# A graph attention layer with residual and layer norm: the mask split 768 to 256 between POOL and TensorE, results made on ScalarE

**Profile.** How to read it: one execution, slowest core, us unless ns; L and a number is a source line. 1 busy time by engine, 2 the same in 40 slices (tenths; PEclk the granted TensorE clock), 3 DMA queues, 4 the chain that set the end, 5 groups by cost and what they waited for, 6 DMA issues and landing times.

```text
span 273.6 us, 6878 instructions
## 1 busy us (share of the span) xinstructions
PE 257.2 (94%) x2580; PEld 196.2 (72%) x2580; DVE 224.5 (82%) x460; ACT 217.9 (80%) x233; POOL 227.3 (83%) x241
## 2 busy tenths in 40 slices
PE   7699999999999999999999999999999999999861
PEld 3267777777777867876787777778777867887650
DVE  1468798979979898888979798898988899788863
ACT  4598987889788987979878897879879797877640
POOL 3667587898997899888997989988998789988755
PEclk9999999999999999999999999999999999999997
DMA  5997343546285534926465452845355444101021
GB/s 146 382 364 283 133 153 120 197 122 211 89 258 166 174 98 132 284 87 193 156 193 181 138 184 81 258 166 186 97 169 168 124 153 151 38 2 41 0 80 38
DMA packets 26769, 42.39 MB, mean 155 GB/s; under 512 B 2160, under 2 KB 18544, under 8 KB 26736
## 3 DMA queue, kind: packets, MB, share of 16 engines
q1 hardware_dynamic: 26736, 41.95, 47.9%
HBM read 37.75 MB, written 4.19 MB: 153 GB/s over the span
## 4 chain that ended last, share of the span: by engine, by line
POOL 64%; issue 30%; DMA 3%; POOLq 1%; SPq 1%; DVE 0%; PE 0%
POOL mask L398 24%; POOL y_out L555 13%; POOL sloped L410 13%; POOL std_inv L544 6%; POOL x_pair L386 6%; DMA adj_in<-in_adj 3%; POOL xs L371 2%; POOLq L397 0%; SPq L569 0%; POOLq L409 0%; POOLq L48 0%; SPq L311 0%; POOLq L552 0%; SPq L566 0%; DVE fault_count L742 0%
## 5 line engine op out<-in xcount | busy, mean ns | idle before, releaser
L485 DVE SCALAR_TENSOR_TENSOR pT_lo<-ps_trans,pT_hi 128x1024 f16<-128x1024 f32 x64 | 78.2, 1222 | 34.3 <-ACT pT_hi L479 34.3
L410 POOL TENSOR_TENSOR sloped<-sloped,mask 128x512 f32<-128x512 f32 x61 | 70.7, 1159 | 31.2 <-ACT sloped L436 31.2
L424 PE MATMUL ps_edge<-hT 128*128 128x512 f16 x384 | 93.2, 378 | 2.7 <-DVE hT L362 1.3
L436 ACT ACTIVATE sloped<-ps_edge 128x1024 f32<-128x1024 f32 x64 | 65.7, 1027 | 35.2 <-PE ps_edge L429 34.3
L499 PE MATMUL ps_out<-x_pair,pT_hi 128*128 128x129 f16 x512 | 90.5, 219 | 1.4 <-DVE y L513 1.4
L502 PE MATMUL ps_out<-x_pair,pT_lo 128*128 128x129 f16 x512 | 90.6, 221 | 0.0
L501 PE MATMUL ps_out<-x_pair,pT_hi 128*128 128x128 f16 x512 | 90.4, 218 | 0.0
L448 DVE CUSTOM_DVE_ANT_0 neg_scores<-ps_edge,sloped 128x1024 f32<-128x1024 f32 x64 | 77.4, 1210 | 3.6 <-ACT sloped L436 3.6
L458 ACT ACTIVATE probs<-neg_scores,row_min 128x1024 f32<-128x1024 f32 x64 | 73.8, 1153 | 2.2 <-DVE row_min L448 1.5
L470 PEld LDWEIGHTS ps_trans<-ident,probs 128*128 128x128 f32 x512 | 58.1, 140 | 20.6 <-ACT probs L458 11.3
L470 PE MATMUL ps_trans<-ident,probs 128*128 128x128 f32 x512 | 66.9, 274 | 4.7 <-DVE pT_lo L485 4.7
(11 more groups left out here) (47 smaller groups left out, 146.0 us busy)
## 6 DMA issues: line engine op xcount, KB each, us to landing
adj_in<-in_adj SPq DMA_DIRECT2D x64, 512.0 KB, 4.0
out<-y_out SPq DMA_DIRECT2D x15, 256.0 KB, 2.5
x_raw<-in_x SPq DMA_DIRECT2D x7, 512.0 KB, 6.0
x_raw<-in_x SPq DMA_DIRECT2D x2, 256.0 KB, 3.1
out<-y_out SPq DMA_DIRECT2D x1, 192.0 KB, 2.1
a_cols<-in_a SPq DMA_DIRECT2D x4, 0.5 KB, 4.5
out<-y_out SPq DMA_DIRECT2D x1, 64.0 KB, 1.6
a<-in_a SPq DMA_DIRECT2D x1, 0.5 KB, 2.0
```

Source lines behind the costliest of these rows:

```text
L410: pool.tensor_tensor(sloped[:, g % 2, c:N], sloped[:, g % 2, c:N], mask[:, g % MASK_SLOTS, c:N], ALU.add).then_inc(masked_ready, 1)
L424: pe.matmul(z[:, c:c + BANK], hT[:, b % 2, kind, t * P:(t + 1) * P], hT[:, b % 2, m, c:c + BANK], start=(kind == 2 and m == 0), stop=(kind ...
L436: act.activation(sloped[:, g % 2, :], ps_edge[:, g % 2, :], ACT.Relu, scale=(1.0 - SLOPE) / SLOPE).then_inc(sloped_ready, 1)
L485: dve.scalar_tensor_tensor(pT_lo[:, g % 2, :], ps_trans[:, :, :].rearrange("p t d -> p (t d)"), P_SCALE, pT_hi[:, g % 2, :], op0=ALU.mult, ...
```

**Timings so far.**

- median of 3 runs: 275.44 us (275.42 to 275.71)
- profiled execution, its own time: 275.46 us
- its span in the trace: 273.6 us
- granted TensorE clock: 0.994
- PE busy: 257.2 us (94%)
- POOL busy: 227.3 us (83%)
- DVE busy: 224.5 us (82%)
- ACT busy: 217.9 us (80%)

**Task.**

```python
def _edge_scores(h, a_k):
    e = einsum('bid,bjd->bij', h * a_k[:, 0], h)
    return leaky_relu(e, negative_slope=0.2)
...
scores = where(adj == 1, e_0, NEG_INF)      # kinds 2 to 4 alike
alpha = softmax(scores, axis=-1)
out = layernorm(x + einsum('bij,bjd->bid', alpha, h), axis=-1)   # eps 1e-5
```

**Modification.** TensorE masks 256 columns instead of 512, between its second and third product, and POOL adds the mask to the other 768. The results move from POOL's `tensor_scalar` to ScalarE's `activation` with a scale and a shift; POOL makes `shift` from the mean and the inverse deviation. The epsilon comes into the variance through the spare column of `xs`, and the vector engine makes the variance for each tile by itself. The last tile's result stays on the vector engine.

```diff
-PE_MASKED = 512
+PE_MASKED = 256
...
+            def mask_part(stop):
+                pe.wait_ge(mask_ready, g + 1)
+                for c in range(0, covered, BANK):
+                    end = min(c + BANK, covered)
+                    last = pe.matmul(z[:, c:end], ident_bf[:, :], mask[:, g % MASK_SLOTS, c:end], start=False, stop=stop)
+                return last
+
+            product(2, 0, True, False)
+            product(2, 1, False, False)
+            if covered == N:
+                product(3, 0, False, False)
+                last = mask_part(True)
+            else:
+                mask_part(False)
+                last = product(3, 0, False, True)
             last.then_inc(edges_ready, 1)
...
-        def eps_parts(dve, g, count):
...
+        def variances(dve, g):
+
+            r = g % Y_SLOTS
+            dve.wait_ge(moments_ready, g + 1)
+            dve.tensor_scalar(variance[:, g:g + 1], y[:, r, D:D + 1], y[:, r, D:D + 1], mean_var[:, r, 1:2],
+                              ALU.mult, ALU.add).then_inc(variance_ready, 1)
+
+        def shifts(pool, n, g, count):
 
             rows = slice(g % Y_SLOTS, g % Y_SLOTS + count)
...
+            pool.wait_ge(variance_ready, g + count)
             pool.tensor_tensor(std_inv[:, rows], variance[:, g:g + count], power[:, 0:count], ALU.pow).then_inc(std_ready, 1)
...
+            pool.tensor_scalar(neg_mean[:, rows], mean_var[:, rows, 0], -1.0, 1.0, ALU.mult, ALU.mult).then_inc(neg_mean_ready, 1)
+            pool.wait_ge(std_ready, n + 1)
+            pool.wait_ge(neg_mean_ready, n + 1)
+            pool.tensor_tensor(shift[:, rows], neg_mean[:, rows], std_inv[:, rows], ALU.mult).then_inc(shift_ready, 1)
+
+        def normalise(act, n, g):
 
             k = g // Q % 2
...
+            act.wait_ge(shift_ready, n + 1)
             if g >= 2 * Q:
 
...
+            r = g % Y_SLOTS
+            return act.activation(y_out[:, k, g % Q, :], y[:, r, 0:D], ACT.Identity, bias=shift[:, r:r + 1],
+                                  scale=std_inv[:, r:r + 1])
...
-            pool.memset(xs[:, :, :, D:D + 1], 0.0)
+            pool.memset(xs[:, :, :, D:D + 1], EPS ** 0.5 * X_SCALE - 1.0)
...
                 if g % Q == 2 and g >= Q:
-                    inverse_std(pool, g // Q - 1, g - Q - 2, Q)
-                if g >= Q + 2:
-                    done = normalise(pool, (g - 2) // Q - 1, g - Q - 2, 1)
-                    if g % Q == 1:
-                        done.then_inc(out_ready, 1)
-            normalise(pool, QUADS - 2, G - Q - 2, 1)
-            normalise(pool, QUADS - 2, G - Q - 1, 1).then_inc(out_ready, 1)
-            inverse_std(pool, QUADS - 1, G - Q, 3)
-            normalise(pool, QUADS - 1, G - Q, 3).then_inc(out_ready, 1)
-            inverse_std(pool, QUADS, G - 1, 1)
+                    shifts(pool, g // Q - 1, g - Q - 2, Q)
+            shifts(pool, QUADS - 1, G - Q, 3)
+            inverse_std(pool, QUADS, G - 1)
...
                 if g + 2 < G:
                     exponentials(act, g + 2)
+                if g >= Q + 2:
+                    done = normalise(act, (g - 2) // Q - 1, g - Q - 2)
+                    if g % Q == 1:
+                        done.then_inc(out_ready, 1)
...
-                if g % Q == 0 and g >= Q:
-                    eps_parts(dve, g - Q, Q)
-                if g % Q == 1 and g >= Q:
-                    variances(dve, g // Q - 1, g - Q - 1, Q)
+                if g >= 2:
+                    variances(dve, g - 2)
```

More of the change, by code:

```diff
@@ L128, in gnn_layer @@
         mean_var = sb("mean_var", [P, Y_SLOTS, 2])
-        eps_part = sb("eps_part", [P, Y_SLOTS])
+        neg_mean = sb("neg_mean", [P, Y_SLOTS])
         std_inv = sb("std_inv", [P, Y_SLOTS])
+        shift = sb("shift", [P, Y_SLOTS])
         variance = sb("variance", [P, G])
@@ L171, in gnn_layer @@
         moments_ready = sem("moments_ready")
-        eps_ready = sem("eps_ready")
+        neg_mean_ready = sem("neg_mean_ready")
         variance_ready = sem("variance_ready")
         std_ready = sem("std_ready")
+        shift_ready = sem("shift_ready")
         last_out_ready = sem("last_out_ready")
@@ L420, in edges, with product @@
                 pe.wait_ge(scores_ready, g - 1)
[L421 to L430, removed]
+            rows = slice(t * P, (t + 1) * P)
+            covered = masked_on_pe(g)
+            def product(kind, m, start, stop):
+                for c in range(0, N, BANK):
+                    last = pe.matmul(z[:, c:c + BANK], hT[:, b % 2, kind, rows], hT[:, b % 2, m, c:c + BANK],
+                                     start=start, stop=stop)
+                return last
[4 more added lines that the diff above has]
+                    last = pe.matmul(z[:, c:end], ident_bf[:, :], mask[:, g % MASK_SLOTS, c:end], start=False, stop=stop)
+                return last
+            product(2, 0, True, False)
[6 more added lines that the diff above has]
+                last = product(3, 0, False, True)
             last.then_inc(edges_ready, 1)
@@ L524, in moments @@
             dve.bn_aggr(mean_var[:, g % Y_SLOTS, :], stats[:, g % Y_SLOTS, :]).then_inc(moments_ready, 1)
-        def eps_parts(dve, g, count):
-            rows = slice(g % Y_SLOTS, g % Y_SLOTS + count)
[L529 to L538, removed]
@@ L540, in inverse_std @@
-        def inverse_std(pool, n, g, count):
-            rows = slice(g % Y_SLOTS, g % Y_SLOTS + count)
-            pool.wait_ge(variance_ready, n + 1)
-            pool.tensor_tensor(std_inv[:, rows], variance[:, g:g + count], power[:, 0:count], ALU.pow).then_inc(std_ready, 1)
-        def normalise(eng, n, g, count):
+        def variances(dve, g):
[3 more added lines that the diff above has]
+                              ALU.mult, ALU.add).then_inc(variance_ready, 1)
@@ L548, in normalise @@
+        def normalise(act, n, g):
             k = g // Q % 2
-            eng.wait_ge(std_ready, n + 1)
+            act.wait_ge(shift_ready, n + 1)
             if g >= 2 * Q:
[L552 to L556, removed]
@@ L557, in normalise, with inverse_std @@
-            return last
+                act.wait_ge(out_stored[k], 16 * (g // (2 * Q)))
+            r = g % Y_SLOTS
+            return act.activation(y_out[:, k, g % Q, :], y[:, r, 0:D], ACT.Identity, bias=shift[:, r:r + 1],
+                                  scale=std_inv[:, r:r + 1])
+        def inverse_std(pool, n, g):
+            r = g % Y_SLOTS
+            pool.wait_ge(variance_ready, g + 1)
+            pool.tensor_tensor(std_inv[:, r:r + 1], variance[:, g:g + 1], power[:, 0:1], ALU.pow).then_inc(std_ready, 1)
@@ L559, in needs_general, with normalise_last @@
+        def normalise_last(dve, n, g):
+            k = g // Q % 2
+            dve.wait_ge(std_ready, n + 1)
+            dve.wait_ge(out_stored[k], 16 * (g // (2 * Q)))
+            r = g % Y_SLOTS
+            dve.tensor_scalar(y_out[:, k, g % Q, :], y[:, r, 0:D], mean_var[:, r, 0:1], std_inv[:, r:r + 1],
+                              ALU.subtract, ALU.mult).then_inc(last_out_ready, 1)
         def needs_general(eng):
@@ L696, in _ @@
                     exponentials(act, g + 2)
+                if g >= Q + 2:
+                    done = normalise(act, (g - 2) // Q - 1, g - Q - 2)
+                    if g % Q == 1:
+                        done.then_inc(out_ready, 1)
+            normalise(act, QUADS - 2, G - Q - 2)
+            normalise(act, QUADS - 2, G - Q - 1).then_inc(out_ready, 1)
+            normalise(act, QUADS - 1, G - Q)
+            normalise(act, QUADS - 1, G - Q + 1)
+            normalise(act, QUADS - 1, G - Q + 2).then_inc(out_ready, 1)
             with act.If(needs_general(act)):
@@ L728, in _ @@
             moments(dve, G - 2)
-            eps_parts(dve, G - Q, 3)
-            variances(dve, QUADS - 1, G - Q, 3)
+            variances(dve, G - 2)
             dve.tensor_scalar(faults[:, 3 * G:3 * G + 1], faults[:, 3 * G:3 * G + 1], A_LIMIT, None, ALU.is_ge)
@@ L735, in _ @@
             statistics(dve, G - 1)
-            eps_parts(dve, G - 1, 1)
             moments(dve, G - 1)
-            variances(dve, QUADS, G - 1, 1)
-            normalise(dve, QUADS, G - 1, 1).then_inc(last_out_ready, 1)
+            variances(dve, G - 1)
+            normalise_last(dve, QUADS, G - 1)
             dve.tensor_scalar(faults[:, 2 * G:3 * G], variance[:, :], VAR_LIMIT, -1.0, ALU.is_lt, ALU.mult).then_inc(faults_step, 1)
```

**Outcome.** Run time went up by 8.7%.

The changed kernel takes 300.72 us (median of four runs, 298.02 to 303.02) against 275.57 us before (median of four): slower, by a ratio of 1.0875 (95% interval 1.0845 to 1.0906). The ratio leaves out the run at 303.02, which lies more than 1.5% above the fastest. The range forecast ended at 299. The profiled execution took 298.02 us with a span of 296.1 us.

The account below looks back on a forecast made before the run. TensorE was nearly always busy (98.8%), ScalarE close behind at about 85%, but the order, ScalarE waiting for POOL's `shift`, was to decide. 275.4 + 17 for waits - 1.4 at the tail = 291 us, range 281 to 299.

Parts of the forecast that it names:

- The size of a stand: ScalarE, every fourth iteration: stands about 2.4 us for `shift`, about 1.6 with `high_x`; next `sloped` 1.9 us late.
- The step that failed: ScalarE's 15 waits for `shift`: of some 2 us each about 0.9 absorbed, so roughly 15 x 1.15 = 17 us net.
- PE's saving: 256 mask columns per tile leave TensorE: half of a 0.22 us matmul over 61 tiles, 6.6 us.
- The tail: POOL at the kernel's end: 3 x 0.8 us of results removed, about 1.4 us of it before the last `std_inv`.
- The way to the other side: ScalarE's waits wholly absorbed by buffers ahead of PE, 6.6 and 1.4 us kept: 267.5 us; chance 0.07 faster by over 0.2%.

**Why the direction was right and the time was too short.**

**Main cause.** The kernel became slower because ScalarE, in every fourth iteration, waited for the shift that POOL makes in that same iteration behind a 1.64 us mask addition, a 1.04 us mask and a 1.01 us `pow`. With the results made one iteration later, nothing else changed, the kernel took 271.11 us; with a bare wait put back at the old place it took 300.60 us, against 300.72 for the change (the kernel before took 274.79 us beside the first two and 275.57 beside the change). The 29.5 us between 271.11 and 300.60 are the wait and what follows from it.

**The size of a stand.** Said beforehand: ScalarE stands idle 2.4 us where no other work fills the iteration and 1.6 us where `high_x` (1.06 us on ScalarE) does, and the next `sloped` comes 1.9 us late. Measured: 2.33 and 1.39 us, with 1.95 and 1.91 us more between the two `sloped`. This step held, although its estimate of 0.3 us for a result was low: one lasts 0.49 us, four in a row 1.64 us, so each further one adds 0.38 us.

**The step that failed.** Said beforehand: about 0.9 us of each wait is absorbed by idle time and PE's saving, so 15 waits cost 15 x 1.15 = 17 us. Measured per batch of two waits: 31.71 us became 34.80. The two waits added 1.95 + 1.91 = 3.86 us between one `sloped` and the next, and only 0.77 came back, 0.38 us per wait. The last of the 15 waits delays no tile, since no `sloped` follows it. Up to the last `sloped` the profiled run lost 278.38 - 255.19 = 23.2 us; less 1.63 for the fallen clock that is 21.6 us, or 1.54 for each of 14 waits. The 0.9 us came without a working. ScalarE's idle time before the next `sloped` (0.78 us) had already been taken off in the 1.9 us, PE's saving is 0.44 us per wait at most (four times 0.11), and PE had little slack, being busy 31.6 of 32 us before the change. PE's transposes wait for `pT_lo`, which waits for ScalarE's `pT_hi`, so that chain restarts only when ScalarE does: the transposes stood 26.5 us between 40 and 270 us, where the kernel before shows 1.6 us between 40 and 250.

**The term that was missing.** The sum had nothing for TensorE's clock. In the profiled run PE's granted clock fell to 0.50, the lower of its two levels (1.2 and 2.4 GHz), after a gap of 2.26 us before the transposes, and that batch cost 1.63 us more. The median lies 2.7 us above the profiled run, whose mean clock was 0.991; the other runs had 0.974 to 0.986. So the clock is put at 1.6 + 2.7 = 4.3 us of the median; the 2.7 is inferred from those mean clocks, not from a trace of these runs. The trace of the kernel with the bare wait put back fits it: at a mean clock of 0.980 it has three such falls, and their batches took 1.6 us more each (36.4 to 36.5 against 34.84). The Trainium skill, "TensorE: Matmul & The Clock Gate", section "What's actually happening", says that a gate sets the array's clock by how busy it has lately been, at half rate when idle. The trace agrees in the level, 0.50.

**The tail.** Said beforehand: 1.4 us saved, since POOL's three results no longer stand before the last inverse deviation. From the last `sloped` to the end, 18.41 us became 17.72: 0.7 saved. The removal itself gave 1.3 us, for the last inverse deviation began 0.08 us behind its variance instead of 1.35 us; about half of that was lost elsewhere in the tail.

**The sum again.** 275.5 + 21.6 - 0.7 + 4.3 = 300.7 us, where the forecast had 275.4 + 17 - 1.4 = 291. The measured terms are differences read from the runs, so they must add up; what they show is the sizes. Neither miss alone leaves the forecast range of 281 to 299: with the waits and the tail at their measured sizes and no clock the sum is 296.4, with the forecast's waits and tail and the clock it is 295.

**The way to the other side.** Said beforehand: if the waits were absorbed wholly, 267.5 us. The kernel without the waits took 271.11: a batch falls from 31.71 to 31.26 us, half of the 0.9 that the shorter mask matmul frees on PE (eight times 0.11). PE is then busy 31.2 of 32 us and ScalarE 30.5; what holds back the other half was not shown.

**The parts.** The mask split alone, with the results left on POOL, took 280.14 us with POOL busy 92% of the span. The results on ScalarE with the mask split left at 512 and 512 took 292.13 us. Each half of the change loses by itself, the second through the same wait; together, without the wait, they gain 1.4% (271.11 against 274.79 us). The results one iteration later with the mask left at 512, and the new order of TensorE's products alone, were not run, so how that gain divides is not shown.

**What to carry to other kernels.**

When a result moves to another engine, look at when its inputs are made within the iteration, and not at its duration alone: an engine that takes its instructions in order passes a wait of about 2 us on to everything queued behind it, here the next tile's `sloped`. If the inputs come from an engine that itself waits for this iteration's output, put the consumer one iteration later; here that took the kernel from 300.72 to 271.11 us and cost no work. When judging how much of a delay is absorbed, count the slack of the chain that feeds the limiting engine, not the idle time of the engine that is delayed.

**What the runs showed of the hardware.**

A ScalarE `activation` of 128x128 from float32 to float32 with scale and bias per row took 491 ns in the mean, but in a row of four each began 0.38 us after the one before (1.64 us for four). A ScalarE `activation` of 128x512 out of PSUM took 582 ns with a fixed scale and 682 ns with a scale per row (means between 40 and 270 us), so a value per row cost 0.10 us there. The Trainium skill, "VectorE: DVE Perf Modes", section "The TRN2 errata — SBUF-src ops pay a fixed extra latency per instruction", gives 350 cycles for a ScalarE copy of 128 elements; at the 1.2 GHz that it lists that is 0.29 us, an estimate. The result operation is no plain copy, since it reads a scale and a bias per row, and the trace has 0.49 us for it. With 0.10 us for each of the two values per row the page's figure would come to 0.49 us, an estimate again.

A gap of 2.26 us in TensorE's matmuls did not always bring the clock down: in the profiled run of the change a gap of 2.26 or 2.27 us came before the transposes six times between 40 and 270 us, and the fall to 0.50, from about 174.8 to 178.2 us, followed one of them. In the run with the bare wait put back such gaps (2.27 or 2.28 us) came six times too, and a fall followed three of them. In the run with the mask split at 512, whose longest such gap was 1.69 us, and in the run with the results one iteration later, no slice before the last showed a lower clock. The change's runs spread over 5 us, those two kernels' over 0.5 and 0.2 us; that the clock makes this difference is inferred.

POOL's addition took 1159 ns for 512 columns and 1644 ns for 768, so 1.9 ns for each further column; its two small operations on 128x4 took 0.19 and 0.20 us, while `pow` on the same shape took 1.01 us.
